# Edge attention: destination logits gathered per four chunks, and a running scan of logit differences

**Profile.** The page is one execution under the profiler, slowest core; times in us unless marked ns, Lnnn a source line. Parts: engine busy times, 40 slices in busy tenths (PEclk is TensorE's granted clock), DMA queues, the critical chain, the costliest instruction groups (busy, mean ns, idle before and its releaser), DMA issues. The chain is left out here.

```text
span 4706.4 us, 89828 instructions
## 1 busy us (share of the span) xinstructions
PE 3444.6 (73%) x19665; PEld 2662.8 (57%) x19752; DVE 3504.0 (74%) x12073; ACT 2428.6 (52%) x6675; POOL 3420.4 (73%) x3543
## 2 busy tenths in 40 slices
PE   4655567658778777769999688855556567776998
PEld 3444466655555555545555567645555555555887
DVE  6666666665444688868988677759999978787888
ACT  1111288874444466655555577755555532222888
POOL 6777677767777677767777677757777757774788
PEclk8788799988999999989999899977777779988999
DMA  5555455546777566645544577744444457775666
GB/s 151 150 150 149 127 158 157 159 146 191 211 210 209 180 204 201 200 150 129 133 132 129 170 215 214 213 124 102 104 103 102 102 154 220 217 213 182 195 224 197
DMA packets 479354, 785.69 MB, mean 167 GB/s; under 512 B 131725, under 2 KB 208408, under 8 KB 479196
## 3 DMA queue, kind: packets, MB, share of 16 engines
q1 hardware_dynamic: 365820, 545.48, 36.0%
q0 software_dynamic: 109760, 235.43, 21.4%
q10 hardware_dynamic: 3616, 3.10, 0.2%
HBM read 493.72 MB, written 289.92 MB: 167 GB/s over the span
## 5 line engine op out<-in xcount | busy, mean ns | idle before, releaser
L135 POOL DMA_INDIRECT e_src<-tmp_x,all_src_idx x784 | 740.8, 945 | 284.6 <-issue 233.2
L135 POOL DMA_INDIRECT n_agg<-tmp_agg,all_last_idx x784 | 742.3, 947 | 282.5 <-issue 238.4
L135 POOL DMA_INDIRECT e_src<-tmp_table,all_src_idx x392 | 418.9, 1069 | 156.0 <-issue 110.6
L135 POOL DMA_INDIRECT n_peak<-tmp_peak,all_last_idx x392 | 391.5, 999 | 139.2 <-issue 119.1
L514 ACT ACTIVATE n_out<-n_y,n_shift,n_rs 128x128 f32<-128x128 f32 x1176 | 480.6, 481 | 0.0
L135 POOL DMA_INDIRECT e_src<-in_x,all_src_idx x392 | 381.9, 974 | 130.7 <-issue 119.2
L135 POOL DMA_INDIRECT n_agg<-tmp_att,all_last_idx x392 | 369.9, 944 | 145.8 <-issue 114.0
L1284 PE MATMUL e_ps_y<-e_basis,e_xT 128*128 128x512 f32 x784 | 354.0, 594 | 0.0
L1805 PE MATMUL e_ps_h<-all_ident,e_src 128*128 128x128 f32 x392 | 93.2, 383 | 297.8 <-issue 237.2
L897 DVE TENSOR_TENSOR_SCAN e_run<-e_gate,e_run,e_ps_h 128x512 f32<-128x512 bf16 x97 | 124.1, 1279 | 241.0 <-PE e_ps_h L942 241.0
L1349 DVE SCALAR_TENSOR_TENSOR e_part<-e_ps_y,e_coef,e_part 128x128 f32<-128x128 f32 x784 | 236.1, 343 | 72.9 <-ACT e_part L1323 65.0
(11 more groups left out here) (345 smaller groups left out, 11479.0 us busy)
## 6 DMA issues: line engine op xcount, KB each, us to landing
tmp_x<-n_out SPq DMA_DIRECT2D x294, 256.0 KB
n_x<-tmp_x SPq DMA_DIRECT2D x294, 256.0 KB
tmp_agg<-e_out SPq DMA_DIRECT2D x196, 256.0 KB
tmp_peak<-e_out SPq DMA_DIRECT2D x98, 512.0 KB, 3.2
tmp_table<-n_tab SPq DMA_DIRECT2D x98, 272.0 KB
tmp_att<-e_out SPq DMA_DIRECT2D x98, 272.0 KB
n_own<-tmp_table SPq DMA_DIRECT2D x98, 272.0 KB
e_keep<-tmp_keep SPq DMA_DIRECT2D x196, 128.0 KB
```

The source lines that it names most:

```text
L135: pool.indirect_dma_start(out[:, k * width:(k + 1) * width], None, table, bass.IndirectOffsetOnAxis(ap=index[:, k:k + 1], axis=0)).then_in ...
```

**Timings so far.**

| what | value |
|---|---|
| time, median of 3 (lowest to highest) | 4704.83 us (4687.46 to 4708.81) |
| profiled execution: its time, its span | 4708.1 us, 4706.4 us |
| busy: PE, PEld, DVE, ACT, POOL | 73%, 57%, 74%, 52%, 73% |
| granted TensorE clock, mean | 0.894 |
| edge attention, first pick to last copy out | 3142.0 to 3820.4 us |
| of its 200 us from 3400: DVE, POOL, PE, ACT busy | 191.4, 154.9, 118.3, 103.5 us |

**Computes.**

```python
h = (x @ W).reshape(n, H, C)                  # n=50000, H=4, C=32
a_src = (h * att_src).sum(-1)
a_dst = (h * att_dst).sum(-1)
alpha = a_src[src] + a_dst[dst]
alpha = jnp.where(alpha >= 0, alpha, NEG_SLOPE * alpha)      # 0.2
m = jax.ops.segment_max(alpha, dst, num_segments=n)
ex = jnp.exp(alpha - m[dst])
denom = jax.ops.segment_sum(ex, dst, num_segments=n)
alpha = ex / denom[dst]
msg = h[src] * alpha[..., None]
out = jax.ops.segment_sum(msg, dst, num_segments=n).reshape(n, HC) + bias
```

**Patch.** In edge attention the destination logits are gathered once for four chunks: 128 pieces of 16 ranks, one for each run of 16 consecutive edges. VectorE picks all 2,048 edges' logits with a one-hot product of 128 x 1,024 and a sum, and they go to the tensor `own` in DRAM and come back in the layout of the chunks. The running maximum is replaced: each leaky logit is moved by one edge through a DMA (the column of the edge before), VectorE forms the difference plus a jump of 1e38 where a destination begins, and one scan `min(0, state) + difference` gives the step against the maximum before. Its negative part is how far an edge lies under its maximum; turned back and added to the logit it gives the maximum. The gate loads go. The decay is written to PSUM, which has one bank for it, and the copy-out banks for num shrink from two to one. The lags grow from at most 3 to at most 7. In edge_max the edge ranks go through DRAM to the new layout, and the jump table takes the place of the pick table.

Of the diff, what is added, with lines that stay; the lines that it takes away are those of the functions above that have no counterpart here.

```diff
+                              ps_f[0][:, 0:K * NCH].rearrange("p (k c) -> p k c", k=K).unsqueeze(3).to_broadcast([P, K, NCH, H]),
+                              BIG, None, ALU.mult).then_inc(s_tables, 1)
             dve.wait_ge(s_tables, 3)
...
             link(dve.tensor_copy(first[:, :], node_rank[:, :, 0]))
             dve.tensor_scalar(quad[:, :], first[:, :], 2, None, ALU.arith_shift_right)
...
+            dve.wait_ge(s_rank, 48)
+            dve.tensor_copy(S["rank16"][:, :], edge_rank[:, :, 0])
+            dve.tensor_tensor(S["apart"][:, :, :], edge_rank[:, :, :], edge_rank[:, :, 0:1].to_broadcast([P, NSUP, G]), ALU.subtract)
...
+            act.wait_ge(s_ranked, 3)
+            act.dma_start(D["rank"].rearrange("(c e) -> c e", e=CH), rank[:, :]).then_inc(s_rank, 16)
+            act.wait_ge(s_rank, 16)
+            act.wait_ge(s_clear, 1)
+            whole = (NSUP - 1) * Q * CH
+            act.dma_start(edge_rank[:, 0:NSUP - 1, :], D["rank"][0:whole].rearrange("(s g j) -> g s j", g=P, j=G)).then_inc(s_rank, 16)
+            act.dma_start(edge_rank[0:(NP - whole) // G, NSUP - 1, :], D["rank"][whole:NP].rearrange("(g j) -> g j", j=G)).then_inc(s_rank, 16)
...
         @block.sync
         def _(sp):
...
+            def shift(c, q, u):
+                sp.wait_ge(s_logit, c + 1)
+                sp.nop(nofuse=True)
+                sp.dma_start(logit[1:P, u, 0:H], logit[0:P - 1, u, K * H:(1 + K) * H]).then_inc(s_shift[u], 16)
+                if reused(c, 1):
+                    sp.dma_start(logit[0:1, u, 0:H], logit[P - 1:P, (u - 1) % SLOTS, K * H:(1 + K) * H]).then_inc(s_shift[u], 16)
+                else:
+                    sp.dma_start(logit[0:1, u, 0:H], logit[0:1, u, H:2 * H]).then_inc(s_shift[u], 16)
             def store(c, q, u):
                 sp.wait_ge(s_out, c + 1)
                 sp.nop(nofuse=True)
+                sp.wait_ge(s_top, c + 1)
+                sp.nop(nofuse=True)
                 sp.dma_start(rows(D["att"], c), out[:, u, :]).then_inc(s_store[u], 16)
...
+            def there(c):
+                return not (isinstance(c, int) and c // Q >= NSUP)
+
+            def put(c, q, u):
+                if u % Q or not there(c):
+                    return
+                s = (SLOTS // Q) * q + u // Q
+                v = u // Q % 2
+                n = (NP - s * Q * CH) // G if isinstance(s, int) and s == NSUP - 1 else P
+                sp.wait_ge(s_picked, s + 1)
+                sp.nop(nofuse=True)
+                sp.dma_start(D["own"][bass.ds(s * Q * CH, n * G), :].rearrange("(g j) h -> g (j h)", j=G), picked[0:n, v, :]).then_inc(s_put, 16)
+
+            def spread_out(c, q, u):
+                if u % Q or not there(c):
+                    return
+                s = (SLOTS // Q) * q + u // Q
+                v = u // Q % 2
+                sp.wait_ge(s_put, 16 * (s + 1))
+                sp.nop(nofuse=True)
+                if reused(s, 2):
+                    sp.wait_ge(s_lin, Q * (s - 1))
+                sp.nop(nofuse=True)
+                n = NCH - s * Q if isinstance(s, int) and s == NSUP - 1 else Q
+                sp.dma_start(mine[:, v, 0:n, :], D["own"][bass.ds(s * Q * CH, n * CH), :].rearrange("(c p k) h -> p c (k h)", c=n, p=P)).then_inc(s_mine[v], 16)
+
+            put(0, 0, 0)
+            spread_out(0, 0, 0)
+            run_chunks(sp, (shift, 0), (lambda c, q, u: spread_out(*later(c, q, u, 2)), 0), (store, 7), (lambda c, q, u: put(*later(c, q, u, 3)), 0))
...
                 gather(pool, s_rows[u], src[:, u, :], W3, D["table"], columns(S["src_idx"], c))
...
+
+            def fetch_near(s):
+                if reused(s, 2):
+                    pool.wait_ge(s_cand, s - 1)
+                pool.nop(nofuse=True)
+                pool.indirect_dma_start(near[:, s % 2, :], None, D["by_rank"],
+                                        bass.IndirectOffsetOnAxis(ap=S["rank16"][:, bass.ds(s, 1)], axis=0)).then_inc(s_near[s % 2], 16)
+
+            fetch_near(0)
+            for c in range(NCH):
+                fetch(c, c // SLOTS, c % SLOTS)
+                if c % Q == 0 and c // Q + 1 < NSUP:
+                    fetch_near(c // Q + 1)
         @block.vector
...
+
+            def pick(c, q, u):
+                if u % Q or (isinstance(c, int) and c // Q >= NSUP):
+                    return
+                s = (SLOTS // Q) * q + u // Q
+                v = u // Q % 2
+                off = S["apart"][:, bass.ds(s, 1), :].rearrange("p s e -> p (s e)").unsqueeze(2).to_broadcast([P, G, G])
+                dve.tensor_tensor(hot[:, v, :, :], off, S["iota"][:, 0:G].unsqueeze(1).to_broadcast([P, G, G]), ALU.is_equal).then_inc(s_hot, 1)
+                dve.wait_ge(s_near[v], 16 * (q + 1))
+                dve.wait_ge(s_hot, s + 1)
+                dve.tensor_tensor(cand[:, v, :, :].rearrange("p (e h) j -> p e h j", h=H),
+                                  near[:, v, :].rearrange("p (j h) -> p h j", h=H).unsqueeze(1).to_broadcast([P, G, H, G]),
+                                  hot[:, v, :, :].unsqueeze(2).to_broadcast([P, G, H, G]), ALU.mult).then_inc(s_cand, 1)
+                dve.wait_ge(s_cand, s + 1)
+                if reused(s, 2):
+                    dve.wait_ge(s_put, 16 * (s - 1))
+                dve.tensor_reduce(picked[:, v, :], cand[:, v, :, :], axis=AX.X, op=ALU.add).then_inc(s_picked, 1)
             def logits(c, q, u):
...
+                dve.wait_ge(s_rows[u], 16 * K * (q + 1))
+                dve.wait_ge(s_mine[u // Q], 16 * (q + 1))
                 a_src = src[:, u, :].rearrange("p (k f) -> p k f", k=K)[:, :, F:F + H]
...
+                dve.tensor_tensor(lin[:, u % 2, :, :], a_src, mine[:, u // Q, u % Q, :].rearrange("p (k h) -> p k h", k=K), ALU.add).then_inc(s_lin, 1)
                 dve.wait_ge(s_lin, c + 1)
...
+                if reused(c, SLOTS):
+                    dve.wait_ge(s_top, c - SLOTS + 1)
+                dve.scalar_tensor_tensor(logit[:, u, H:(1 + K) * H].rearrange("p (k h) -> p k h", k=K), lin[:, u % 2, :, :], 0.2,
+                                         lin[:, u % 2, :, :], ALU.mult, ALU.max).then_inc(s_logit, 1)
+
+            def rises(c, q, u):
+                dve.wait_ge(s_shift[u], 32 * (q + 1))
+                dve.tensor_tensor(delta[:, u % 2, :], logit[:, u, H:(1 + K) * H], logit[:, u, 0:K * H], ALU.subtract).then_inc(s_delta, 1)
+                dve.wait_ge(s_delta, c + 1)
+                if reused(c, 2):
+                    dve.wait_ge(s_wide, c - 1)
+                dve.tensor_tensor(rise[:, u % 2, :], delta[:, u % 2, :], S["jump"][:, bass.ds(c, 1), :].rearrange("p c f -> p (c f)"), ALU.add).then_inc(s_rise, 1)
+
+            def tops(c, q, u):
+                dve.wait_ge(s_back, c + 1)
+                if reused(c, SLOTS):
+                    dve.wait_ge(s_store[u], 16 * q)
+                dve.tensor_tensor(out[:, u, :].rearrange("p (k f) -> p k f", k=K)[:, :, F + H:W3],
+                                  ps_t[:, :].rearrange("p (k h c) -> p k h c", k=K, h=H)[:, :, :, 0],
+                                  logit[:, u, H:(1 + K) * H].rearrange("p (k h) -> p k h", k=K), ALU.add).then_inc(s_top, 1)
+
+            def steps(c, q, u):
                 dve.wait_ge(s_turned, c + 1)
...
+                if reused(c, 2):
+                    dve.wait_ge(s_part, 2 * (c - 1))
+                carry = 0.0
                 if reused(c, 1):
...
+                    dve.wait_ge(s_step, c)
+                    carry = step[:, (u - 1) % 2, CH - 1:CH]
+                else:
+                    dve.wait_ge(s_zero, 1)
+                dve.tensor_tensor_scan(step[:, u % 2, :], zero[:, :], ps_a[u % 2][:, :], carry, ALU.min, ALU.add).then_inc(s_step, 1)
             def sums(c, q, u):
...
+                dve.wait_ge(s_grow, c + 1)
+                dve.tensor_tensor(wrow[:, u % 2, :], grow[:, u % 2, :], ps_h[u % 2][:, :], ALU.mult).then_inc(s_wrow, 1)
                 if reused(c, SLOTS):
                     dve.wait_ge(s_back, c - SLOTS + 1)
                 first, second = 0.0, 0.0
@@ -1787,76 +1889,80 @@
                     dve.wait_ge(s_scan, 2 * c)
                     first = den[:, (u - 1) % SLOTS, CH - 1:CH]
                     second = num[:, (u - 1) % SLOTS, CH - 1:CH]
...
+                dve.wait_ge(s_decay, c + 1)
+                dve.tensor_tensor_scan(den[:, u, :], ps_decay[:, :], grow[:, u % 2, :], first, ALU.mult, ALU.add).then_inc(s_scan, 1)
                 dve.wait_ge(s_wrow, c + 1)
...
+                dve.tensor_tensor_scan(num[:, u, :], ps_decay[:, :], wrow[:, u % 2, :], second, ALU.mult, ALU.add).then_inc(s_scan, 1)
+
+            pick(0, 0, 0)
+            run_chunks(dve, (tops, 6), (logits, 0), (steps, 3), (sums, 4), (rises, 1), (lambda c, q, u: pick(*later(c, q, u, 3)), 0))
...
             def back(c, q, u):
                 pe.wait_ge(s_scan, 2 * (c + 1))
...
                 if reused(c, 1):
                     pe.wait_ge(s_out, c)
...
+                    pe.wait_ge(s_top, c)
```

(179 more changed lines are left out.)

12 lines of the change are left out of this document (removed).

**Effect.** Run time stayed within half a per cent, up by 0.49%.

| what | before | after |
|---|---|---|
| time, median of 12 (lowest to highest), us | 4697.58 (4687.46 to 4710.43) | 4721.56 (4710.28 to 4733.91) |
| ratio after / before, 95% interval | | 1.0049 (1.0036 to 1.0062) |
| profiled execution, span, us | 4706.4 | 4732.2 |
| edge attention, first destination sum (e_lin) to last store issue, us | 3142.5 to 3820.4: 677.9 | 3148.0 to 3847.6: 699.6 |
| first e_lin to last e_lin, per chunk | 6.80 | 6.90 |

The account below looks back on a forecast made before the run. VectorE was taken to bound edge attention; a 70 us gain by work would be lost in a VectorE-ScalarE loop (5 us lost), and with start, drain and early waits about +9 us gave 4714 us, range 4654 to 4762.

Parts of the forecast that it names:

- a gain by work of 70 us: Edge attention: by work alone, 0.7 us saved on each of 98 chunks, or 70 us.
- a loop of waits between two engines: Edge attention: ScalarE waits for VectorE's rise, VectorE for ScalarE's passes; mean 6.85 us against 6.8, 5 us lost over 98 chunks.
- VectorE bounded the stage before, with GpSimd's gathers close behind: Edge attention before: VectorE busy 191 of 200 us; five GpSimd gather issues a chunk, about 1.1 us each, gaps of 0.3.
- VectorE's work falls to 6.1 us a chunk: Edge attention: passes, carry copy and small pick go, small operations and large pick come; VectorE falls to about 6.1 us.
- A plain turn takes 6.4 us: Edge attention, three turns of four: ScalarE passes 3.0 us, product and two scans 3.0, rise 0.4; 6.4 us.
- The pick comes to 2.9 us, its turn to 8.2: Edge attention, every fourth chunk: 1.2 us twice for 1,024 elements and 0.4 for 256; turn 4.8 + 3.4 us.
- The turn with the pick is VectorE's work alone: Edge attention, fourth turn: VectorE has 1.9 us plus the 2.9 us pick to do, then 3.4; 8.2 us.
- Start, drain, and early waits: Edge attention's ends: first logits wait about 3 us, deeper pipeline's drain costs about 9 more, 5 to 10 of waits go.
- early waits on the rank gather: Early waits on the rank gather disappear, saving 5 to 10 us.
- The way to the other side: Edge attention: ScalarE's passes overlap the loop more than counted, VectorE's 6.1 us set the pace; about 4655 us.

**Why the prediction held.**

The forecast was 4714 us: a gain by work of 70 us, eaten by a loop of waits between two engines. The runs gave 4721.56 us. The main cause of the outcome is the loop between VectorE and ScalarE through the rise (the difference of neighbouring logits plus the jump, with which ScalarE's turn begins), which the change puts at the end of VectorE's turn, with only the pick behind it. The pick is VectorE's one-hot comparison, product and sum that finds the destination logits, now of four chunks at once. With the rise moved ahead of the scans, and nothing else changed, the kernel took 4623.41 us, 0.9825 of the kernel before, where the change as made is at 1.0049.

- **VectorE bounded the stage before, with GpSimd's gathers close behind.** That VectorE bounded it held. With the new gather and pick put on the old scan, GpSimd's busy time fell by 30 us in 200 and the kernel slowed to 1.0043. VectorE had 3.7 us of pick per four chunks in the place of 0.5 a chunk. That GpSimd lay close behind did not: the forecast's own five issues of 1.1 us with gaps of 0.3 make 7.0 us, more than the turn of 6.8, and with the new scan five gathers a chunk fitted into 6.39 us.
- **VectorE's work falls to 6.1 us a chunk.** Held: freed from the loop, the kernel ran at 5.93. The pick took more than forecast (3.8 us against 2.9) and the rest less (5.15 against 5.3), and the two partly cancel.
- **A plain turn takes 6.4 us: five ScalarE passes, 3.0 us, then product, two scans and rise, 3.4.** Held: 6.40 us from rise to rise, VectorE idle for 1.25 of them. A useless pass of 0.69 us a chunk on VectorE, 68 us of work, cost 12 to 17 us.
- **The pick comes to 2.9 us, its turn to 8.2.** Mis-sized. The product over 1,024 elements had been put at 1.2 us, along the line from 64 elements (0.24) to 512 (0.68); it took 2.00, nearly 2 ns an element against 1.2 ns in the sum over the same elements. The pick's three operations span 3.8 us and its turn takes 8.78. The 0.58 us more in that turn are the 0.14 us a chunk between 6.85 and the 6.99 measured.
- **The turn with the pick is VectorE's work alone, and the other three gain nothing from its gather.** Held, and it explains why the two halves of the change, the new scan and the new pick, do not add. The new scan with the old pick made the kernel faster (0.9929) at 6.39 us a chunk, since the small pick lies within VectorE's wait and costs nothing there. Replacing it by the large pick saves nothing in three turns. In the fourth the pick fills that turn's own wait of 1.25 us and adds 2.4 us to it, 0.6 a chunk: 6.99.
- **Start, drain, and early waits: +3, +9 and -5 to -10 us, with +5 for the loop, about +9 in all.** By the traces the first addition of destination logits (e_lin) came 19.7 us behind the last store of the feature table, before 18.6: +1. The last e_lin to the last store went from 17.9 to 29.8 us: +12. The first eight intervals of e_lin came out 6.6 us shorter, and the 89 behind them 16.4 us longer (0.18 us each) where 5 had been forecast. Together 22.8 us, near the 24 us of the medians. The largest miss is the pace, 11 us short, by the price of the pick.
- **The 5 to 10 us of early waits on the rank gather go.** Right in size and mostly by luck. VectorE's waits did not go (18.5 us before on the rank gather, 8.7 of them ahead of the first e_lin; now 15.8 on the source rows and 3.8 on the trip through DRAM). With the new scan and the old gather of ranks the first eight intervals already took 49.1 us, against 53.9 before and 47.3 in the changed kernel, so most of the gain came without taking that gather away. Which part of the new scan gives it was not tried.
- **The way to the other side, VectorE's 6.1 us setting the pace, 4655 us.** It did not come, as the loop is there. Its price does not follow from the forecast's own terms: a gain of 0.7 us x 98, less about 4 us for start, drain and early waits, makes about 4640. With the rise early, where VectorE does set the pace, the kernel took 4623.41 us.

That the time came within 8 us of the forecast is in part luck: the change was put at +9 us and was +24, but the forecast started from 4704.83 us, the median of three, and the kernel before then measured 4697.58. The start, the drain and the first intervals are read from one profile each. Whether a pick split over several turns would bring the pick's turn down was not tried.

**What to carry to other kernels.**

Where engines run fixed turns, price a change by the longest chain that comes back to its own start, not by each engine's sum: here about 0.8 us of VectorE's work a chunk was freed and a 3.0 us chain on ScalarE, hung on an operation at the end of VectorE's turn, took it back. Put the operation that starts another engine's turn as early as its inputs allow; that one move was worth about 100 us of 4721. And a bulky step that runs once in four turns cannot borrow the slack of the other three when a loop ties the turns together: of the pick's 3.8 us its own turn's wait hid 1.25, and the rest was paid.

**What the runs showed of the hardware.**

A gather issue that begins on GpSimd while VectorE runs an operation with both inputs in SBUF is held until that operation ends. The kernel before:

```profile
3500.70 1.27 DVE L1790 TENSOR_TENSOR_SCAN e_den<-e_decay,e_den,e_grow 128x512 f32<-128x512 f32 x1
...
3501.24 1.49 POOL L135 DMA_INDIRECT e_src<-tmp_table,all_src_idx  x1 [0.30 <-issue]
...
3501.90 1.26 DVE L1792 TENSOR_TENSOR_SCAN e_num<-e_decay,e_num,e_wrow 128x512 f32<-128x512 f32 x1
```

The scan ends at 3501.97 and the issue at 3502.73, 0.76 us later, where an undisturbed one takes 0.94. From 3300 to 3720 us 61 of 310 issues lasted over 1.1 us; 51 of them began under the den scan and 10 under the moved pass. In the kernel with the new scan, which reads the decay from PSUM, and the old pick per chunk none of 337 did, and the source gathers' mean fell from 1079 to 944 ns. In the changed kernel all 17 long ones of 255 began under the one-hot comparison or the 1,024-element product, and the second one shown ended 0.78 us behind the product's end at 3518.06:

```profile
3515.84 1.01 POOL L143 DMA_INDIRECT e_src<-tmp_table,all_src_idx  x1 [2.59 <-issue]
3517.15 1.69 POOL L143 DMA_INDIRECT e_src<-tmp_table,all_src_idx  x1 [0.30 <-issue]
```

Only the beginning of an issue is held. All 78 long ones of the two kernels ended 0.75 to 0.82 us behind the end of the operation under which they began, and that rest ran on under the next operation with two SBUF inputs: the num scan in the first fence, the product (from 3516.06) for the 1.01 us issue that began under the one-hot comparison. Issues that began under no such operation took their 0.94 us, also where one started before they ended, and so did 62 that began in the last 0.15 us of the den or the num scan.

So in the kernel before GpSimd showed no idle time of its own. Five undisturbed issues of 0.94 us with gaps of 0.30 make 6.2 us a chunk; with the held ones, issues and gaps filled the turn of 6.8 (over 3300 to 3700 us those of both gathers sum to 401 us), as the den scan held one issue in 51 of 62 turns and set GpSimd in step with VectorE. It looked like a second bound and was none.

The Trainium skill, SBUF — State Buffer, "Who interferes with whom", states that a VectorE instruction with two SBUF inputs contends with a GpSimd instruction that reads SBUF. These rows agree with it, if an issue reads SBUF at its beginning, which no run here shows. The same section of the Trainium skill tells of a probe in which `tensor_tensor` did not stall DMA, and infers as the reason that descriptor generation needs the write interface and `tensor_tensor` takes only the read interface. For these gathers that does not hold, since the issues above waited under TENSOR_TENSOR operations too.
